# Self-attention, output projection and context projection in one block, and two reorderings in cross-attention, in a four-stage decoder layer

### What is the reference?

```python
# x: (4, 512, 1024), ctx: (4, 64, 1024), all float32
x = layernorm(x + self_attention(x))        # 32 query heads of 32, 8 key heads, causal, then @ Wo (1024 x 1024)
x = layernorm(x + cross_attention(x, ctx))  # 32 query heads of 128, 8 key heads, 64 context rows per batch, biases
x = layernorm(x + ffn(x))                   # base product plus 8 gated experts of rank 16
```

### Which lines change?

Self-attention and the projections share one block, and their shared semaphores are not cleared between them. The last step of self-attention, now outside the loop, no longer scores or turns a further group. In it the output weights' splits go between the heads on ScalarE and VectorE, and GpSimd splits the first 128 attended rows before the last group's merge. The staging buffers of the context product get places of their own, and two of its loads change order. In cross-attention, `turn_p` and the split of its result for batch 1 move from the end of a step to behind the first third of the next step's scores, and odd tiles of x are turned through the two `t_ps` banks.

```diff
 # attend, TensorE
-                    ahead = lambda u: score(n + 1, 1 - parity, lap + parity, j, u)
-                    turn_p(n + (j + 1) // GQ, (j + 1) % GQ, 0)
+                    def ahead(u):
+                        if not last:
+                            score(n + 1, 1 - parity, lap + parity, j, u)
+                    if not last or j < GQ - 1:
+                        turn_p(n + (j + 1) // GQ, (j + 1) % GQ, 0)
...
 # attend, ScalarE, in the step over the heads j
+            def split_w_hi(k):
+                act.wait_ge(w_loaded, 16 * KD)
+                nc.scalar.copy(w_part[0][:, k], w_raw[:, k]).then_inc(w_hi, 1)
...
+                    if last:
+                        split_w_hi(j)
...
             copy_out(NG - 1, 1)
+            for k in range(GQ, KD):
+                split_w_hi(k)
 # attend, VectorE
+            for j in range(GQ - 1):
+                split_lo(NG - 1, j + 1, 0)
+                split_lo(NG - 1, j + 1, 1)
+                if j == 0:
+                    invert(NG - 1, GQ - 1)
+                split_w_lo(j)
+            for k in range(GQ - 1, KD):
+                split_w_lo(k)
 # attend, GpSimd
+            step(NG - 1, last=True)
+            state["split_first"](pool)
             merge(NG - 1)
 # project_out_and_context
+        def split_first(pool):
+            pool.wait_ge(state["scored"], UNITS * GQ * NG)
+            split_rows(pool, 0, 0)
...
-            for tt in range(TPB):
+            for tt in range(1, TPB):
+                if tt == 1:
+                    pool.wait_ge(state["mixed"], GQ * NG)
                 split_o(0, tt)
...
-        @block.tensor
-        def _(pe):
+        def project_tensor(pe):
+            pe.wait_ge(state["raised"], TPB * GQ * NG)
...
-            sp.wait_ge(ct_split, 1)
-            load_wkv(4)
-            sp.wait_ge(wkv_split, 1)
-            load_wkv(5)
             sp.wait_ge(o_split[1], 2 * B)
             load_wkv(6)
             load_wkv(7)
+            for s in range(2):
+                sp.wait_ge(summed[s], 2 * B + CR)
+            load_wkv(4)
+            load_wkv(5)
 # cross_attend
+        x_bank = lambda t, i: (t_ps if t % 2 else s_ps)[i][:]
...
                 for i in range(2):
-                    pe.wait_ge(x_split[i], HT * hf + t + CR)
+                    pe.wait_ge(x_split[i], HT * hf + max(t - 1, 0) + CR)
                     for k in range(TPB):
-                        last = nc.tensor.transpose(s_ps[i][:, k * P:(k + 1) * P], ...)
+                        last = nc.tensor.transpose(x_bank(t, i)[:, k * P:(k + 1) * P], ...)
...
                             score(n, uses, b, blocks)
+                            if b == 0 and i == 0 and not first(pr):
+                                turn_p(n - 1, 1)
                             mix_last(3 * b + i)
...
                     mix_last(7)
-                    turn_p(n, 1)
 
                 pairs(pe, hf, step)
+                turn_p(XPAIRS * hf + XPAIRS - 1, 1)
 # cross_attend, ScalarE (VectorE: the same)
                     split_wo(n)
+                    if not first(pr):
+                        split_p(n - 1, 1)
                     for b in range(HB):
...
-                    split_p(n, 1)
```

More of the change, by code:

```diff
@@ L70, in project_qkv @@
         w = [sb(f"wqkv{n}", [P, KD, NKV * GW], F32R) for n in ("h", "l")]
+        x_high = sb("xTh", [P, 2, KD, L], F32R)
         w_raw = sb("w_raw", [P, 4, WH])
         x_raw = sb("x_raw", [P, 2, L])
-        x = [sb(f"xT{n}", [P, 2, KD, L], F32R) for n in ("h", "l")]
+        x = [x_high, sb("xTl", [P, 2, KD, L], F32R)]
         cs = sb("cs", [P, TPB, 2, HD])
@@ L395, in load_first_group, with attend @@
     load_v(sp, g, 0)
-def attend(nc, c, groups, attended, wo, w_raw, w_loaded):
+UNITS = 3
+def attend(nc, c, groups, attended, wo, w_raw, w_part, state):
     with ExitStack() as ctx:
@@ L410, in attend @@
         low, total, share = (sb(n, [P, GQ, TPB]) for n in ("low", "total", "share"))
-        UNITS, RING = 3, 4
+        RING = 4
         sc = ctx.enter_context(nc.psum_tensor("sc", [P, RING, BANK], F32))
@@ L420, in attend @@
         shifted = [sem(f"shifted{half}", 32) for half in range(2)]
-        block = ctx.enter_context(nc.Block())
+        w_loaded, w_hi, w_split = sem("w_loaded"), sem("w_hi"), sem("w_split")
+        state.update(scored=scored, raised=raised, mixed=mixed, out_copied=out_copied, merged=merged, w_split=w_split)
         TW = 3 * P
@@ L432, in staged, with attend_sync @@
             return v_pad[:, bass.ds(n % 2, 1), :, places, :].rearrange("p s k a d -> p (s k) a d")
-        @block.sync
-        def _(sp):
+        def attend_sync(sp):
             def shift(n, half, slot):
@@ L443, in step @@
                 for j in range(GQ):
-                    sp.wait_ge(scored, UNITS * (GQ * (g - 1) + j) + UNITS)
-                    load_q(sp, groups, j, q_group)
+                    if q_group is not None:
+                        sp.wait_ge(scored, UNITS * (GQ * (g - 1) + j) + UNITS)
+                        load_q(sp, groups, j, q_group)
                     if j == 0 and (not isinstance(g, int) or g > 2):
@@ L449, in step @@
                         shift(g - 2, 0, 1 - slot)
-                    if j == 3:
+                    if j == 3 and q_group is not None:
                         sp.wait_ge(v_staged, g)
@@ L455, in step @@
                 if wo_at is not None:
+                    if not isinstance(wo_at, int) or wo_at:
+                        sp.wait_ge(w_loaded, 16 * wo_at)
                     sp.dma_start(w_raw[:, bass.ds(wo_at, 1), :], wo[bass.ds(wo_at * P, P), :].rearrange("(k p) n -> p k n", p=P)).then_inc(w_loaded, 16)
@@ L466, in _ @@
                 step(2 * m + 2, 1, 2 * m + 2, 2 * m + 3)
-            step(NG - 1, 0, NG - 1, 0)
-            step(NG, 1, 0, None)
+            step(NG - 1, 0, NG - 1, None)
+            step(NG, 1, None, None)
             shift(NG - 2, 1, 0)
@@ L471, in _, with attend_tensor @@
             shift(NG - 1, 1, 1)
[L472 to L477, removed]
-        @block.tensor
-        def _(pe):
+        def attend_tensor(pe):
             def score(n, slot, lap, j, u, first=False):
@@ L525, in mix, with step @@
                     last.then_inc(mixed, 1)
-            def step(n, lap, parity):
+            def step(n, lap, parity, last=False):
                 for j in range(GQ):
-                    ahead = lambda u: score(n + 1, 1 - parity, lap + parity, j, u)
-                    turn_p(n + (j + 1) // GQ, (j + 1) % GQ, 0)
+                    def ahead(u):
[3 more added lines that the diff above has]
+                        turn_p(n + (j + 1) // GQ, (j + 1) % GQ, 0)
                     ahead(0)
-                    turn_p(n + (j + 1) // GQ, (j + 1) % GQ, 1)
+                    if not last or j < GQ - 1:
+                        turn_p(n + (j + 1) // GQ, (j + 1) % GQ, 1)
                     ahead(1)
@@ L543, in _, with attend_scalar @@
             pe.wait_ge(zeroed, 3)
-            with pe.Fori(0, NG // 2) as m:
+            with pe.Fori(0, NG // 2 - 1) as m:
                 step(2 * m, m, 0)
                 step(2 * m + 1, m, 1)
-        @block.scalar
-        def _(act):
+            step(NG - 2, NG // 2 - 1, 0)
+            step(NG - 1, NG // 2 - 1, 1, last=True)
+        def attend_scalar(act):
             def stage_v_hi(n, first=False):
@@ L570, in split_hi, with step, later, following @@
                 nc.scalar.copy(turned_to(0, j, part), turned_in(part)).then_inc(pT_hi, 1)
-            def step(n, first=False):
+            def split_w_hi(k):
+                act.wait_ge(w_loaded, 16 * KD)
+                nc.scalar.copy(w_part[0][:, k], w_raw[:, k]).then_inc(w_hi, 1)
+            def step(n, first=False, last=False):
                 for j in range(GQ):
-                    later = lambda u: exponent(n + (j + 3) // GQ, (j + 3) % GQ, u)
-                    following = lambda part: split_hi(n + (j + 1) // GQ, (j + 1) % GQ, part)
+                    def later(u):
+                        if not last or j + 3 < GQ:
+                            exponent(n + (j + 3) // GQ, (j + 3) % GQ, u)
+                    def following(part):
+                        if not last or j + 1 < GQ:
+                            split_hi(n + (j + 1) // GQ, (j + 1) % GQ, part)
                     later(0)
@@ L584, in step @@
                     later(2)
-                    if j == 1:
+                    if j == 1 and not last:
                         stage_v_hi(n + 1, first=first)
+                    if last:
+                        split_w_hi(j)
             act.wait_ge(zeroed, 3)
@@ L595, in _, with attend_vector @@
             step(0, first=True)
-            with act.Fori(1, NG) as n:
+            with act.Fori(1, NG - 1) as n:
                 step(n)
+            step(NG - 1, last=True)
             copy_out(NG - 1, 1)
-        @block.vector
-        def _(dve):
+            for k in range(GQ, KD):
+                split_w_hi(k)
+        def attend_vector(dve):
```

(116 more changed lines are left out.)

19 lines of the change are left out of this document (5 added, 14 removed).

### What does the profiler show before the change?

The page is one execution under the profiler, slowest core; times in us unless marked ns, Lnnn a source line. Parts: engine busy times, 40 slices in busy tenths (PEclk is TensorE's granted clock), DMA queues, the critical chain, the costliest instruction groups (busy, mean ns, idle before and its releaser), DMA issues. The chain is left out here.

```text
span 2288.1 us, 39531 instructions
## 1 busy us (share of the span) xinstructions
PE 2213.4 (97%) x12466; PEld 1889.0 (83%) x12466; DVE 1666.9 (73%) x2973; ACT 1102.9 (48%) x2453; POOL 974.3 (43%) x1106
## 2 busy tenths in 40 slices
PE   8999999999999799989999999989999999989997
PEld 7888788888888688978888888878888888879997
DVE  4765499999999644547777777777777777776665
ACT  4221299999999200353443433443344433444442
POOL 4554288888888666212222222212222222232221
PEclk9999999999999899999999999999999999999998
DMA  5444255444444263632122212263122212132111
GB/s 191 150 132 133 90 139 146 111 110 110 110 110 100 100 229 149 239 129 74 55 73 73 73 55 73 74 216 115 55 73 73 73 56 72 55 121 74 73 63 48
DMA packets 134041, 240.07 MB, mean 105 GB/s; under 512 B 50176, under 2 KB 59392, under 8 KB 133984
## 3 DMA queue, kind: packets, MB, share of 16 engines
q1 hardware_dynamic: 127648, 216.26, 30.4%
q10 hardware_dynamic: 6336, 23.07, 2.5%
HBM read 165.87 MB, written 52.43 MB: 95 GB/s over the span
## 5 line engine op out<-in xcount | busy, mean ns | idle before, releaser
L1348 DVE TENSOR_TENSOR acc<-o_ps,acc 128x512 f32<-128x512 f32 x504 | 337.7, 687 | 103.7 <-PE o_ps L1187 96.2
L646 POOL TENSOR_TENSOR probs<-probs,share 128x128 f32<-128x128 f32 (+3 forms) x520 | 360.2, 724 | 70.2 <-DVE share L615 70.2
L1422 POOL TENSOR_TENSOR xp<-xp,xshare 128x512 f32<-128x512 f32 x64 | 66.8, 1044 | 636.4 <-DVE xshare L1337 636.4
L1258 ACT CAST uh<-gu_ps 64x512 fp32r<-64x512 f32 x256 | 148.8, 581 | 305.2 <-PE gu_ps L1147 302.0
L565 ACT ACTIVATE probs<-sc,low 128x128 f32<-128x128 f32 (+3 forms) x524 | 292.3, 605 | 0.0
L1323 DVE TENSOR_TENSOR ul<-gu_ps,uh 64x512 fp32r<-64x512 f32 x256 | 176.3, 689 | 86.4 <-ACT uh L1258 84.6
L619 DVE TENSOR_TENSOR pTl<-tp,pTh 128x512 fp32r<-128x512 f32 (+1 forms) x258 | 210.2, 815 | 6.6 <-ACT pTh L570 1.1
L1157 PE MATMUL s_ps<-x1Th,gh 128*128 128x512 f32 x512 | 208.8, 408 | 1.5 <-DVE x1Tl L1354 0.8
L1415 POOL TENSOR_TENSOR xwol<-xwo_raw,xwoh 128x512 fp32r<-128x512 f32 x128 | 161.7, 1295 | 113.4 <-ACT xwoh L1252 113.4
L1187 PE MATMUL o_ps<-uh,xpTh 128*128 128x512 f32 x504 | 203.7, 404 | 2.3 <-DVE acc L1348 2.3
L1157 PE MATMUL s_ps<-x1Tl,gh 128*128 128x512 f32 x512 | 202.9, 396 | 0.0
(11 more groups left out here) (224 smaller groups left out, 5504.4 us busy)
## 6 DMA issues: line engine op xcount, KB each, us to landing
wq_raw<-in_wqT_dram SPq DMA_DIRECT2D x32, 1024.0 KB, 4.9
xwo_raw<-in_xa_wo_dram SPq DMA_DIRECT2D x32, 1024.0 KB, 4.8
qT<-qs SPq DMA_DIRECT2D x396, 64.0 KB, 1.8
x_raw<-in_xT_dram SPq DMA_DIRECT2D x32, 256.0 KB, 3.1
qs<-qk_hi SPq DMA_DIRECT2D x32, 256.0 KB, 2.0
qs<-qk_lo SPq DMA_DIRECT2D x32, 256.0 KB, 2.0
rest<-both SPq DMA_DIRECT2D x64, 128.0 KB, 2.2
attended<-both SPq DMA_DIRECT2D x64, 128.0 KB, 2.3
```

The lines of the kernel that those rows point to most:

```text
L646: nc.gpsimd.tensor_tensor(s, s, share[:, j, q:q + 1].to_broadcast([P, PW[q]]), ALU.mult).then_inc(shared, 1)
L1348: nc.vector.tensor_tensor(a, sum_bank(n, t, j), a, ALU.add).then_inc(added[j], 1)
```

### What were the times without the change?

| what | before |
|---|---|
| time, median of 3 runs | 2290.62 us (2290.35 to 2291.04) |
| time of the profiled execution | 2289.83 us |
| its span, granted clock | 2288.1 us, 0.989 |
| busy: TensorE, its weight loads, VectorE, ScalarE, GpSimd | 97%, 83%, 73%, 48%, 43% |
| self-attention's last product ends, output projection's first starts | 748.55, 761.71 us |
| granted TensorE clock: 744 to 748.5, 748.5 to 761.7, 761.7 to 765.3, 765.3 to 770 us | 1.00, 0.62, 0.50, 0.99 |
| turning of x in the first half, first to last product | 988.4 to 1005.5 us |
| 1498 to 1519.5 us (turning of x in the second half): TensorE, VectorE busy | 20.44, 20.16 of 21.50 us |
| self-attention, mean of one search for the lowest score on VectorE (L611) | 604 ns |
| idle of TensorE before its turn of scores (L1166), in all | 3.1 us, 4 times |

### What was predicted before the run?

TensorE, busy 97% of the span, was taken to set the pace wherever the change acts. Gains of 15 + 2 - 2 + 10.5 + 3.5 = 29 us gave 2262 us, 8 times in 10 between 2252 and 2274.

### What happened to the run time?

The edit saved 1.5% of the run time.

The changed kernel takes 2257.15 us (median of 4, 2256.4 to 2257.46), beside 2290.83 us of the kernel before on the same chip (2290.35 to 2291.32). The ratio is 0.9853 (95% interval 0.9835 to 0.987): 33.7 us faster. The forecast was 2262 us.

A forecast was written before the change was run, and what follows sets the result against it.

The forecast's parts named there:

- The turn of the probabilities: Cross-attention, last turn of each step: thirty of TensorE's 32 waits for GpSimd (11.2 us in all) go, 10.5 us gained.
- The border: Between self-attention and output projection: the 13.16 us gap and half-clock loss both go, 13.2 + 1.8 = 15 us gained.
- the last step: Self-attention's last step: shorter by about 2 us, as scores and one head's turn leave.
- a wait at the second tile: Output projection: GpSimd must split the second tile's rows under one 11 us tile; 2 us of new waiting charged.
- The banks: Turning of x: four banks bring it to VectorE's pace, about 1 us for each two tiles, 3.5 us in all.
- The turning of x in the second half: Second half's turning of x: VectorE already busy 20.16 of 21.5 us, so no gain counted.
- The way to a slower kernel: Cross-attention: TensorE waits 1.3 us in each of 30 steps, 39 us come back, about 2301 us; slower given 0.03.

### Why the total came out near the forecast while its terms did not

The main cause of the 33.7 us is that TensorE, busy 97% of the span, lost three kinds of idle time. Each was measured by undoing it alone in the changed kernel: turning the probabilities back later in cross-attention is worth 21.1 us, the joined border between self-attention and the output projection 8.3 us, turning x through four PSUM banks instead of two 7.9 us. They add to 37.3 us, 3.7 more than the whole. Read from the starts of the same products before and after, the three are 18.9, 7.6 and 6.0 us and add to 32.5; why undoing them one by one costs more is not shown. Half-clock stretches at other places (6.8 instead of 3.4 us at the start of the feed forward with the turn put back) and the 1 us by which the kernel before itself differed between these runs may be part of it. The forecast of 2262 us was 5 us high, and that it came so near was luck: the border was forecast about 7 us too high, the turn and the banks about 15 us too low.

- **The turn of the probabilities: right mechanism, half the size.** The forecast took TensorE's 32 waits for GpSimd from the list of waits, 11.2 us, and counted 10.5. With the turn put back the kernel took 2278.28 us, 21.1 us more. The list measures a matmul's wait from the drawn end of the last one. The drawn end lies 0.17 us behind the moment when the next could have started, and the weights for the turns can't be loaded under it. The weight-load rows of the same wait say 24.5 us for the kernel before and 2.7 us after; they would have given a forecast close to what was measured.
- **The border: the step that failed.** The forecast said that with the first rows and the first weights split during the last step the whole 13.16 us gap and its 1.8 us of half clock go, gained 2 us in the last step, and charged 2 us for a wait at the second tile. Measured: 8.3 us in all. Of the gap 3.91 us stayed, at the first tile; the half clock stayed too and now covers 5.3 us of products instead of 3.6, at a cost of about 0.4 us for each pair of products. The second tile waited for nothing. The last step gave its 2 us (1.9): from the first to the last mixing product are 455.5 us before and 453.6 us after. The cause of what stayed is GpSimd. It can split the first rows only after the last head's probabilities and a merge, 6.5 us of work that begins 2.6 us before TensorE's last mixing product ends; the forecast charged GpSimd for the second tile and not for this. And four of its operations were stretched by the weight splits that run on VectorE beside them: 3.74 us instead of 2.76 for the last head, 2.27 instead of 1.27 for the merge, 1.06 instead of 0.20 for an operation of one element a partition, 3.34 instead of 2.38 for the low part. The last two are stretched in the kernel before too (1.05 and 3.33 us), and the 3.38 us that the forecast took for the low part alone was such a stretched one. With zeros written in place of those splits the short times came back, the gap fell to 1.08 us, the clock stayed at full and the kernel took 2252.21 us, 4.9 us less. The VectorE splits pay as well: 1.21 us for one that begins first, up to 3.34 us for one that begins while GpSimd's low part runs; the 2.09 us a split of the forecast was a mean of both kinds. The Trainium skill, SBUF — State Buffer, section "SBUF: two separate sides", says that GpSimd and a VectorE operation with two SBUF inputs share a port pair that one of them locks for a whole instruction while the other blocks. The trace agrees: an operation on 128x1 elements took 1.06 us instead of 0.20 and ended 0.06 us behind the VectorE split that had begun before it. An operation with one operand was not tried.
- **The banks: right mechanism, half the size.** The forecast was that four banks bring the turning of x to VectorE's pace, 3.27 us for two tiles instead of 4.24, and counted 3.5 us. With two banks alone put back the kernel took 2265.05 us, 7.9 us more, 5.9 of it in the first turning. VectorE does two tiles in 2.99 us, not 3.27, as its operations start before the drawn end of the one ahead; and the first tiles had been slower still, at a clock of 0.50 (990.8 to 994.0 us in the kernel before), where the changed kernel stays at 1.00. That TensorE's pauses between two banks brought the half clock is argued, not shown.
- **The turning of x in the second half, nothing counted:** right, two banks cost 0.4 us there.
- **The way to a slower kernel,** that the splits now standing ahead of the sums make TensorE wait 1.3 us a step, did not come about: a step takes 30.60 us instead of 31.21 (means of 14 steps).
- **Not foreseen:** self-attention's first mixing starts 1.7 us later, and 1.1 us are lost ahead of the turning of x. With the border undone both are gone (293.0 us, and 1.3 us instead of 2.4 from the last context product to the first turn). Which part of the joined block costs it was not tried.

The clock also took back a gain in a case where the cause was plain. With GpSimd's split of the first rows ahead of one merge the gap fell from 3.9 to 1.9 us and the projections ended 2.6 us earlier, yet the kernel took 2257.01 us, the same time: the granted clock was 0.50 from 979.3 to 982.5 us in the turning of x, 230 us later, where the changed kernel has 1.00; the turning took 1.4 us more, and 0.9 us went ahead of the feed forward. The Trainium skill, TensorE: Matmul & The Clock Gate, section "HAM oscillation — how this bites in real kernels", tells that waits between bursts of products bring the half clock back, so that the next burst starts slow. The trace agrees at the border, where products after a gap of 3.9 us ran at 0.50 and after a gap of 1.08 us at 1.00; it does not follow everywhere, as products after the 2.15 us ahead of the turning of x ran at 1.00 in the changed kernel.

### What carries over to other kernels?

Take the price of a wait of TensorE from the weight-load rows, or from start to start of the products around it, and not from the matmuls' idle time: here 24.5 us against 11.2, where undoing 30 of the 32 waits measured 21.1. When work of VectorE is moved beside GpSimd's last link to TensorE, look at whether it reads two SBUF operands: here it stretched that link by about 1 us an operation, and writing zeros in its place gave 4.9 us. A gain of 2 to 3 us at a border is safe only once the half-clock stretches behind it have been looked at as well.

### What did the runs show of the hardware?

- GpSimd and VectorE hold each other up when both run two-operand instructions from SBUF, and the one that begins second waits for the end of the first: GpSimd's 128x512 sum took 2.27 us instead of 1.27, its 128x1 operation 1.06 instead of 0.20, VectorE's 128x1024 difference 1.21 us when it began first and up to 3.34 us when it began second. VectorE's writes of zeros (0.91 us each) do not slow GpSimd: its sum took 1.27 us and its low part 2.38 us beside them.
- With the same code in the turning of x, the granted clock was 1.00 in one kernel and 0.62 over 3.7 us (0.50 from 979.3 to 982.5) in another whose work arrived 2.5 us earlier; in both TensorE had stood still for 2.15 us just before.
- At the border the clock was at 0.50 for 3.4 us with a pause of 1.9 us, for 6.8 us (750.7 to 757.5) with one of 3.9 us and for 13.5 us (751.9 to 765.4) with one of 13.2 us, and not at all with one of 1.08 us. The longer half clock began inside the pause, so what it cost the products does not follow the pause: 3.4, 5.3 and 3.6 us of them ran slow.
